# Tile 5 normalized from PSUM, and the last part's steps reordered, in a cross-attention and state-space kernel

## The diff under test

Tile 5 is no longer copied to SBUF: its normalization reads PSUM, all three steps before the second chunk's maximum of tile 7, and the next tile's first product waits for it in place of the copy. The first scan of part 0 moves one step ahead. GpSimd, TensorE and VectorE do the last part's steps in another order, with the mean's matmuls split from the residual rows. The scaled sum is written to a bank of its own for the absolute value, whose ScalarE step adds the bias; the skip product comes in a step of its own. One buffer of transposes moves from bank 0 to bank 2.

```diff
--- before.py
+++ after.py
@@ -78,7 +78,7 @@
 
 STAGES = {"project": [24], "rc_rep": [24], "b_low": [24], "rs": [25], "dt_bias": [26],
           "dt": [27], "dtx": [27], "dta": [28, 28, 28, 28, 29, 30, 30, 31], "b_diag": [28, 28, 28, 28],
-          "dtx_cols": [28], "dtx_low": [28], "decay": [29, 29, 30, 30, 31], "u": [29], "scan": [30]}
+          "dtx_cols": [28], "dtx_low": [28], "decay": [29, 29, 30, 30, 31], "u": [29], "scan": [29]}
 POOL_BY_TURNS = [f"{name} {i}" for i in range(4) for name in ("dta", "b_diag")]
 TIMETABLE = [(step, k, i, name) for k, (name, at) in enumerate(STAGES.items()) for i, step in enumerate(at)]
 TIMETABLE = sorted((step, POOL_BY_TURNS.index(f"{name} {i}") if f"{name} {i}" in POOL_BY_TURNS else -1 if k < 7 else 99, k, i, name)
@@ -269,13 +269,13 @@
     z_ps = [(bank[2] if p == LAST else misc)[:, n:3 * n].rearrange("p (h q) -> p h q", h=2) for p, (_, n) in enumerate(PARTS)]
     ms_ps = [misc[:, 3 * n:4 * n] for _, n in PARTS]
     bT_ps = [bank[5][0:K3, 0:STATE] if p == LAST else misc[0:K3, P:P + STATE] for p in range(NP)]
-    dtxT_ps = [(bank[0] if p == LAST else misc)[0:K3, 2 * P:4 * P] for p in range(NP)]
+    dtxT_ps = [(bank[2] if p == LAST else misc)[0:K3, 2 * P:4 * P] for p in range(NP)]
 
 
     def ps_pair(b, k):
         return b[:, P + 2 * NLAST * k:P + 2 * NLAST * (k + 1)].rearrange("p (h q) -> p h q", h=2)
 
-    rguess1 = ps_pair(misc, 0)
+    rguess1, zabs1 = (ps_pair(misc, k) for k in range(2))
     xw1, xD1 = (ps_pair(bank[0], k) for k in range(2))
     red_ps = [[bank[2 * h][:, 0:256] if p == LAST else bank[1][:, 256 * h:256 * h + 256] for h in range(2)] for p in range(NP)]
     fw_ps, c_ps, out_ps, var_ps, fT_ps = bank[3], bank[4], bank[5], bank[6], bank[1]
@@ -628,6 +628,8 @@
                     b_spread(pool, p, i).then_inc(s_bd, 1)
                 if name == "seed_decay":
                     pool.wait_ge(s_o, TILES)
+                    pool.wait_ge(s_dt[p], 1)
+                    pool.wait_ge(s_negA, 1)
                     pool.tensor_tensor(seed, dt_[p][:, :, 0:1].broadcast_to([P, 2, STATE]), negA[:], ALU.mult).then_inc(s_seed0, 1)
                 if name == "seed":
                     pool.wait_ge(s_seed1, 1)
@@ -649,13 +651,15 @@
             pool.memset(dA[LAST][:, :, :, 0], 0.0).then_inc(s_decay0, 1)
             for i in range(6):
                 tail(0, "gate", i)
-            for i in range(SG[LAST]):
+            for i in range(3):
                 tail(LAST, "b_diag", i)
+            tail(LAST, "seed_decay", 0)
             tail(LAST, "dta", 0)
-            tail(LAST, "seed_decay", 0)
             tail(LAST, "seed", 0)
-            for i in range(1, 4):
-                tail(LAST, "dta", i)
+            tail(LAST, "dta", 1)
+            tail(LAST, "b_diag", 3)
+            tail(LAST, "dta", 2)
+            tail(LAST, "dta", 3)
             tail(0, "gate", 6)
             tail(LAST, "seed", 1)
             tail(LAST, "dta", 4)
@@ -771,10 +775,13 @@
                 if name == "softplus":
 
                     act.wait_ge(s_z[p], 1)
-                    z = z_ps[p] if p == LAST else zdt0[:]
-                    link(act.activation(sp[p][:], z, ACT.Abs))
-                    if p < LAST:
-                        act.activation(dt_[p][:], z, ACT.Relu)
+                    if p == LAST:
+                        for h in range(2):
+                            mark(act.activation(sp[p][:, h], zabs1[:, h], ACT.Abs, bias=dtb_c[:, h:h + 1]))
+                        sync()
+                    else:
+                        link(act.activation(sp[p][:], zdt0[:], ACT.Abs))
+                        act.activation(dt_[p][:], zdt0[:], ACT.Relu)
                     link(act.activation(sp[p][:], sp[p][:], ACT.Exp, scale=-1.0))
                     act.activation(sp[p][:], sp[p][:], ACT.Ln, bias=one_c[:]).then_inc(s_sp, 1)
                 if name == "b_high":
@@ -823,7 +830,7 @@
                         exp_of_chunk(t - 1, 2)
                     if t >= 1 and c == 1:
                         exp_of_chunk(t - 1, 3)
-                    if t >= 2 and c == 1:
+                    if 2 <= t < TILES - 1 and c == 1:
                         copy_o(t - 2)
                     if t >= 2 and c == 3:
                         copy_oT(t - 2)
@@ -966,9 +973,9 @@
 
             def normalize_o(t, k):
 
-                o = oraw if t < TILES - 2 else o_of(t)
+                o = oraw if t < TILES - 3 else o_of(t)
                 if k == 0:
-                    if t < TILES - 2:
+                    if t < TILES - 3:
                         dve.wait_ge(s_oraw, t + 1)
                     else:
                         dve.wait_ge(s_pv, NG * (t + 1))
@@ -1009,16 +1016,18 @@
                 rs0, rs1 = rs[p][:, 0, :], rs[p][:, 1, :]
                 if name == "project":
 
-                    dve.wait_ge(s_bcp, p + 1)
                     if p < LAST:
+                        dve.wait_ge(s_bcp, p + 1)
                         dve.wait_ge(s_zp, p + 1)
-                    dve.tensor_copy(bc[p][STATE:P, :], bc_ps[p][STATE:P, :]).then_inc(s_bc, 1)
-
+                        dve.tensor_copy(bc[p][STATE:P, :], bc_ps[p][STATE:P, :]).then_inc(s_bc, 1)
                     dve.wait_ge(s_ms, p + 1)
                     if p == LAST:
                         dve.wait_ge(s_dt[0], 1)
                     dve.tensor_scalar(ve[:, 1, 0:n], ms_ps[p], 1.0 + RMS_EPS, RMS_EPS * LN_EPS, ALU.mult, ALU.add).then_inc(s_var1, 1)
                     dve.tensor_scalar(ve[:, 0, 0:n], ms_ps[p], LN_EPS, None, ALU.add).then_inc(s_var, 1)
+                    if p == LAST:
+                        dve.wait_ge(s_bcp, p + 1)
+                        dve.tensor_copy(bc[p][STATE:P, :], bc_ps[p][STATE:P, :]).then_inc(s_bc, 1)
                 if name == "b_low":
 
                     low = slice(2 * NLAST, K3)
@@ -1033,18 +1042,19 @@
                     newton(rnew[:, :, 0:n], rs[p][:], rguess1, ve[:, :, 0:n])
                 if name == "dt_bias" and p == LAST:
                     dve.wait_ge(s_zp, p + 1)
-                    link(dve.tensor_tensor(z_ps[p], z_ps[p], spread(rs1, p), ALU.mult))
-                    dve.tensor_tensor(z_ps[p], z_ps[p], dtb_c[:].unsqueeze(2).broadcast_to([P, 2, n]), ALU.add).then_inc(s_z[p], 1)
-
+                    dve.tensor_tensor(zabs1, z_ps[p], spread(rs1, p), ALU.mult).then_inc(s_z[p], 1)
+                    mark(dve.tensor_tensor(z_ps[p], z_ps[p], spread(rs1, p), ALU.mult))
                     dve.wait_ge(s_xwA, 4)
-                    mark(dve.tensor_tensor(xw1, xw1, spread(rs1, p), ALU.mult))
+                    link(dve.tensor_tensor(xw1, xw1, spread(rs1, p), ALU.mult))
+                    mark(dve.tensor_tensor(z_ps[p], z_ps[p], dtb_c[:].unsqueeze(2).broadcast_to([P, 2, n]), ALU.add))
+                    link(dve.tensor_tensor(xw1, xw1, spread(rs1, p), ALU.mult))
+                if name == "skip":
+
                     link(dve.tensor_tensor(xD1, xD1, spread(ve[:, 1, 0:n], p), ALU.mult))
-                    mark(dve.tensor_tensor(xw1, xw1, spread(rs1, p), ALU.mult))
                     link(dve.tensor_tensor(xD1, xD1, spread(rs1, p), ALU.mult))
                     dve.tensor_tensor(xD[p][:], xD1, spread(rs0, p), ALU.mult).then_inc(s_xD[p], 1)
                 if name == "dt" and p == LAST:
                     dve.wait_ge(s_sp, p + 1)
-                    dve.wait_ge(s_z[p], 1)
                     dve.scalar_tensor_tensor(dt_[p][:], z_ps[p], 0.0, sp[p][:], ALU.max, ALU.add).then_inc(s_dt[p], 1)
                 if name == "dtx" and p == LAST:
                     dve.wait_ge(s_dt[p], 1)
@@ -1126,14 +1136,17 @@
                 for c in range(NG):
                     step = 4 * t + c
 
-                    if t >= 2 and c == 1:
+                    if t == TILES - 1 and c == 1:
+                        for k in range(3):
+                            normalize_o(t - 2, k)
+                    if 2 <= t < TILES - 1 and c == 1:
                         normalize_o(t - 2, 0)
                     chunk_max(t, c)
-                    if t >= 2 and c == 1:
+                    if 2 <= t < TILES - 1 and c == 1:
                         normalize_o(t - 2, 1)
                     if t >= 1:
                         low_of_group(t - 1, c)
-                    if t >= 2 and c == 1:
+                    if 2 <= t < TILES - 1 and c == 1:
                         normalize_o(t - 2, 2)
                     if t >= 2 and c == 3:
                         add_out(t - 2)
@@ -1177,15 +1190,17 @@
             tail(0, "scan", 5)
             for name in ("project", "b_low", "rs", "dt_bias", "dt", "dtx"):
                 tail(LAST, name, 0)
+            tail(LAST, "skip", 0)
+            tail(LAST, "dtx_low", 0)
             tail(0, "scan", 6)
-            tail(LAST, "dtx_low", 0)
             tail(LAST, "scan", 0)
             tail(0, "scan", 7)
             tail(LAST, "scan", 1)
             tail(LAST, "scan", 2)
             tail(LAST, "scan", 3)
+            tail(LAST, "scan", 4)
```

(28 more changed lines are left out.)

## What the kernel has to compute

```python
x = x + cross_attention(layernorm(x), ctx)   # 16 heads, 64 queries, 1601 keys of width 192
x = x + ssm(layernorm(x))
x = x + ffn(layernorm(x))                    # 256x256, both sides rounded to a 6-bit grid

def cross_attention(x, ctx):
    attn = softmax(q @ k.T / 8)              # per head
    return concat(attn @ v) @ Wo + bo

def ssm(x):                                  # one chunk of 64 tokens, 256 channels, 64 states
    xn = rmsnorm(x) * norm_w
    delta_lo, B, C = split(xn @ x_proj.T)
    dt = softplus(delta_lo @ dt_proj.T + dt_bias)
    for t in tokens:
        h = exp(dt[t] * A) * h + dt[t] * B[t] * xn[t]
        y[t] = sum_over_states(h * C[t])
    return (y + xn * D) @ out_proj.T
```

## The kernel as it stood

| | |
|---|---|
| time, median of 3 | 180.06 us |
| the profiled execution's own time | 180.8 us |
| span of the slowest core in it (core 7) | 179.2 us |
| spans of all cores | 176.9 to 179.2 us |
| granted clock, mean, by core | 0.857 to 0.875 |
| busy share PE, DVE, ACT, POOL | 83%, 56%, 43%, 35% |
| share of the last chain on PE | 71% |

### Its profile

How to read it: one execution, slowest core, us unless ns; L and a number is a source line. 1 busy time by engine, 2 the same in 40 slices (tenths; PEclk the granted TensorE clock), 3 DMA queues, 4 the chain that set the end, 5 groups by cost and what they waited for, 6 DMA issues and landing times.

```text
span 179.2 us, 3491 instructions; the slowest of 8 cores (176.9 to 179.2 us)
## 1 busy us (share of the span) xinstructions
PE 149.1 (83%) x969; PEld 134.4 (75%) x969; DVE 99.9 (56%) x213; ACT 76.9 (43%) x217; POOL 62.1 (35%) x87
## 2 busy tenths in 40 slices
PE   5645999899999999999999707998987299999423
PEld 5634998798989999998999606997875188888211
DVE  1281646587475385665563893147726566592451
ACT  2132078777547455445456710725124388310010
POOL 4054053732102000001156995011527899700000
PEclk9955599999999999999999965559999855699975
DMA  3999999200000000000070000000001600000000
GB/s 73 222 277 309 291 314 209 59 0 0 4 0 5 0 4 0 4 0 4 2 234 0 4 0 0 2 0 2 4 0 39 197 4 2 0 2 0 5 0 15
DMA packets 6289, 10.23 MB, mean 57 GB/s; under 512 B 925, under 2 KB 3902, under 8 KB 6142
## 3 DMA queue, kind: packets, MB, share of 16 engines
q1 hardware_dynamic: 6270, 10.00, 20.2%
HBM read 9.92 MB, written 0.08 MB: 56 GB/s over the span
## 4 chain that ended last, share of the span: by engine, by line
PE 71%; DVE 8%; issue 5%; DMA 4%; SPq 3%; POOL 3%; ACT 2%; DVEq 0%; ACTq 0%; POOLq 0%
PE bank L1292 12%; PE bank L1432 8%; PE bank L1275 7%; PE bank L1294 5%; DMA decay<-wq 4%; PE bank L1343 4%; PE bank L1256 4%; PE bank L1414 4%; PE bank L1262 3%; PE bank L1259 3%; PE bank L1265 3%; PE bank L1266 3%; DVE olow L978 3%; PE bank L1326 2%; PE bank L1329 2%
## 5 line engine op out<-in xcount | busy, mean ns | idle before, releaser
L1292 PE MATMUL bank<-rows,ptH 128*128 128x386 f32 (+1 forms) x104 | 35.9, 395 | 0.7 <-DVE qpL L939 0.7
L953 DVE TENSOR_REDUCE cmax<-bank 128x1 f32<-128x384 f32 (+2 forms) x32 | 18.1, 566 | 16.5 <-PE bank L1266 16.3
L1294 PE MATMUL bank<-rows,ptL 128*128 128x194 f32 (+1 forms) x104 | 27.3, 262 | 0.0
L718 ACT ACTIVATE ptH<-bank 128x384 fp32r<-128x384 f32 (+1 forms) x32 | 16.5, 518 | 24.7 <-PE bank L1275 24.5
L964 DVE TENSOR_TENSOR ptL<-bank,ptH 128x384 fp32r<-128x384 f32 (+1 forms) x32 | 18.7, 586 | 12.4 <-ACT ptH L718 12.3
L1067 DVE TENSOR_TENSOR_SCAN state<-decay,bank 128x512 f32<-128x512 f32 x16 | 19.0, 1209 | 7.9 <-PE bank L1417 5.0
L1292 PEld LDWEIGHTS bank<-rows,ptH 128*128 128x128 f32 (+1 forms) x104 | 20.9, 201 | 0.9 <-issue 0.9
L1294 PEld LDWEIGHTS bank<-rows,ptL 128*128 128x128 f32 (+1 forms) x104 | 21.2, 204 | 0.2
L1275 PE MATMUL bank<-ident,prob 128*128 128x128 f32 (+1 forms) x104 | 17.9, 293 | 0.0
L1432 PE MATMUL bank<-decay,ident 128*128 128x256 f32 x64 | 17.7, 415 | 0.0
L710 ACT ACTIVATE prob<-bank,nmax 128x384 f32<-128x384 f32 (+2 forms) x32 | 17.3, 593 | 0.7 <-DVE nmax L957 0.6
(11 more groups left out here) (243 smaller groups left out, 283.5 us busy)
## 6 DMA issues: line engine op xcount, KB each, us to landing
decay<-wq SPq DMA_DIRECT2D x4, 256.0 KB, 7.9
decay<-wk SPq DMA_DIRECT2D x4, 256.0 KB, 7.9
wo_s<-wo SPq DMA_DIRECT2D x1, 1024.0 KB, 10.5
bcr<-bc_scratch SPq DMA_DIRECT2D x2, 512.0 KB, 4.5
ct<-bc_scratch SPq DMA_DIRECT2D x2, 512.0 KB, 5.0
state<-ctxT SPq DMA_DIRECT2D x4, 192.0 KB, 6.6
bcr<-ctx SPq DMA_DIRECT2D x2, 288.0 KB, 10.4
state<-ctxT SPq DMA_DIRECT2D x2, 256.0 KB, 5.8
```

What stands on the lines that cost most here:

```text
L953: ins = dve.tensor_reduce(cmax[:, t % 2, c:c + 1], bank[c][:, 0:n], AX.X, ALU.max)
L1292: pe.matmul(o_of(t)[:, 0:RW], ptH[i % PT_BUFS][0:m, k, :], rows[0:m, k0 + k, :], start=k0 + k == 0, stop=False)
L1294: last = pe.matmul(o_of(t)[:, 0:RH], ptL[i % PT_BUFS][0:m, k, :], rows[0:m, k0 + k, 0:RH], start=False, stop=k0 + k == KT - 1)
```

## Measured

The edit saved 6.8% of the run time.

The changed kernel takes 167.44 us in the median of 4 runs (167.21 to 168.09), the kernel before 179.9 us in the 4 runs compared with them: a ratio of 0.932 (95% interval 0.927 to 0.936), 12.5 us less. The profiled execution took 168.09 us with a span of 166.5 us on its slowest core, core 0.

What follows compares the result with a forecast made beforehand. It took one VectorE instruction, tile 5's low-half normalization from SBUF, to bound the kernel where the change acts first. Gains of 5.9 + 5.5 + 2 + 1.5 = 14.9 us gave 165.0 us, 8 times in 10 between 161.5 and 170.0.

Steps and rivals of the forecast that it cites:

- That reading: Tile 5's low-half normalization: VectorE waits for GpSimd on an SBUF-to-SBUF operation, 5.29 us, which a PSUM source avoids.
- TensorE's stop ahead of tile 5's transposes: Behind tile 5's normalization: TensorE's stop of 6.57 us shrinks to some 0.7 us, 5.9 us gained.
- the stretch behind it: TensorE's work after the stop: the clock stays up, 8.5 us in place of 14, 5.5 us gained.
- The last part's first update: Last part: three spreads, earlier seed and one link less to dt bring TensorE's start forward by about 2 us.
- The rest of the last part: After the first update: residual rows and reductions fill TensorE's wait, scans set the pace, another 1.5 us gained.
- The rival outcome: Tile 5's PSUM read waits for GpSimd just as long and holds the product's bank: about 182 us; slower given 0.03.

## Review

### Why the prediction was right in its direction and 2.4 us too low

The main cause of the measured 12.5 us is that tile 5's product is no longer read from SBUF while GpSimd works without a break. With that part alone the kernel took 171.43 us against 179.92 us beside it; with everything but that part 176.94 us. In the kernel before, one VectorE instruction that takes 0.31 us in other tiles took 5.29 us, TensorE stood still for 6.6 us behind it, and then ran at half clock for most of 13 us. With GpSimd held back at that place, nothing else changed, the same instruction on the same SBUF tile took 0.33 us and the kernel 175.4 us. The prediction had read the slow instruction as VectorE waiting for GpSimd because its source lay in SBUF. That reading was right, and so was the remedy: from PSUM it takes 0.42 us with GpSimd as busy as before. The Trainium skill says in "SBUF — State Buffer", section "Who interferes with whom", that VectorE in a two-port mode, or with two SBUF inputs while GpSimd reads SBUF, contends with GpSimd for a shared pair of ports. The two forms tried here fit that: a tensor times a scalar per partition took 5.29 us, and a product of two tensors in SBUF, tried in its place, 5.38 us (kernel 180.36 us); no run shows in which mode the first of them ran. The same place says that the loser is blocked for the whole instruction of the other; here it waited through about five of 1.0 us.

The prediction was 165.0 us, between 161.5 and 170.0; the measured 167.44 us lie inside that range. It took four terms, 14.9 us in all, from 179.9 us. Term by term, on core 0 (the slowest of the changed kernel's profiled execution, 177.7 us before and 166.5 after) and core 2 (176.9 and 163.9):

- TensorE's stop ahead of tile 5's transposes was to shrink from 6.57 to some 0.7 us, 5.9 us gained. Measured were 6.1 us on both cores (from tile 4's residual sum to those transposes 14.1 us before, 8.0 after).
- Without the stop the clock was to stay up, so that the stretch behind it would take 8.5 us in place of a window of 14, 5.5 us gained: this is the term that was mis-sized most. From those transposes to the last residual sum 3.9 us came on core 0 and 3.7 on core 2. The mechanism was right: in the kernel before, with TensorE's pause filled with 24 products whose results nobody reads and everything else kept, that stretch was granted full clock and shrank from 24.7 to 19.9 us on core 2, 4.8 us for the clock alone. Two things were wrong with the size. The window of 14 us (on core 7, the slowest before) held 0.74 us of the stop, which the first term had counted already, and reached 0.33 us past the first product of tile 7; from the transposes to that product it was 12.93 us. And at full clock this took 9.28 us on core 0, not 8.5: the 1.5 us of waits came as reckoned (0.74, 0.46 and 0.32 us), but TensorE is busy for 7.76 us of it, where the busy time scaled by the clock had given 6.9. Busy time does not shrink in full proportion to the clock here.
- The last part's first update was to come about 2 us earlier, by three of GpSimd's spreads ahead of the seed's decay in place of four, the seed ahead of another product, and one step less on the way to dt. Measured from the last residual sum it came 0.8 us earlier on core 0 and 1.4 on core 2. The chain to dt hardly shortened (5.78 us from that sum before, 5.61 after, core 2): the step that adds the bias left it, 0.34 us, but ScalarE now takes the absolute value in two halves, 0.24 us longer to its next step. The rest is the earlier seed and the fourth spread put off: before, ScalarE's copy that the update needs stood behind the seed's exponential and began 8.5 us after the sum; it now begins after 7.0 us (core 2). On core 0 the reductions, now ahead in TensorE's queue and slower at half clock, put off the transposes that this copy reads: they start 0.75 us after VectorE's product has ended, on core 2 after 0.14 us.
- The rest of the last part was to gain 1.5 us, because TensorE's waits would be filled and the scans would set the pace: it gained 1.7 us on core 2 and 0.3 on core 0. The clock did not stay up. TensorE still stands for 1.91 us before the third update, and the stretch runs at 0.84 on core 2; on core 0 the clock had already fallen ahead of the first update (0.81 there against 1.00) and the stretch took 22.69 us at 0.77 instead of 21.2. On three of the 8 cores it fell so early, the slowest among them, and the slowest core is the time. In the 25 us before that fall TensorE had stood still for 0.74 us at most, as on the cores where the clock held.

On core 0 the terms sum to 6.1 + 3.9 + 0.8 + 0.3 = 11.1 us of a span that is 11.2 us shorter, on core 2 to 6.1 + 3.7 + 1.4 + 1.7 = 12.9 of 13.0; forecast were 14.9. Between the slowest cores, core 7 before and core 0 after, the spans differ by 12.7 us; 1.1 us of that arose ahead of tile 4's residual sum, where the change does nothing. The other order of the last part is thus worth 1.1 to 3.1 us, and 3.0 us in the median in the run that had everything but the PSUM part. The rival outcome, that the read from PSUM would wait for GpSimd too and hold the bank (about 182 us), did not come about.

What stays open is why the wait lasts so long. GpSimd went from one instruction to the next about five times while VectorE waited. In all the kernels that had the wait it ended at one place of GpSimd's work, 1.1 to 1.2 us after the start of the first of its four like products, whichever form the instruction had and however early it began. Yet another VectorE instruction with SBUF inputs, in the run with GpSimd held back, was in and out in 0.99 us at the first such change. No run here shows what decides it. That the clock fell because of the 6.6 us stop is shown, since it held on all 8 cores when the stop was filled. Why it falls on some cores and not on others with the same pauses is not.

### What to carry to other kernels

Look for one instruction whose time is far above that of its own line elsewhere: its mean hides it, and the busy share calls the wait work. Where such an instruction of VectorE reads SBUF beside a GpSimd that never pauses, read the source from PSUM if it is there already (0.42 us here), or give GpSimd a gap (0.33 us). Then count the stop twice, once for its length and once for what the clock does after it, and look at the stretches behind: with the stop filled, 4.8 us gained in one stretch left 2.6 us in the kernel's time. And take a forecast's window from instruction to instruction, not from round numbers, and its time from the core whose clock falls most.

### What the runs showed of the hardware

- A VectorE instruction with its operands in SBUF, 0.31 us elsewhere, took 5.29 to 5.69 us beside GpSimd instructions of 1.0 us each, waiting through several of them and not only to the end of one. From PSUM it took 0.42 us beside the same work.
- One fall of the clock cost 4.8 us in the stretch behind the 6.6 us stop that caused it (24.7 against 19.9 us for the same work, core 2).
- Behind a stop of 1.91 us the clock fell on three of 8 cores and held on five, in one execution of one program: 24.15 against 19.95 us for the same work.
